# Reordering the opening of a fused conditional-mix, LoRA and base-projection kernel

**Trace summary.** One profiled execution on the slowest core, in us unless ns is written; L12 is line 12 of the kernel. 1 busy time (PEld: TensorE's weight loads), 2 busy tenths in 40 slices (PEclk: granted clock), 3 DMA queues, 4 the chain that ended last, 5 costly groups with the idle time before them and its releaser, 6 DMA issues.

```text
span 115.3 us, 2085 instructions
## 1 busy us (share of the span) xinstructions
PE 111.2 (96%) x690; PEld 98.9 (86%) x690; DVE 61.5 (53%) x202; ACT 27.0 (23%) x72; POOL 18.0 (16%) x72
## 2 busy tenths in 40 slices
PE   6989999999999999999999999999999999999990
PEld 6979888889898988989898888989898898988890
DVE  2167996726265382726547282644728264563651
ACT  4089143104021210402121030312113040211110
POOL 3706787002020200202020020200000000000000
DMA  2999999302020110202010020202002020200214
GB/s 67 313 340 351 299 386 385 139 0 94 0 97 0 40 51 0 91 0 97 3 63 28 0 91 0 96 4 86 5 0 91 0 95 2 91 0 0 91 38 144
DMA packets 6171, 10.60 MB, mean 92 GB/s; under 512 B 658, under 2 KB 1426, under 8 KB 6162
## 3 DMA queue, kind: packets, MB, share of 16 engines
q1 hardware_dynamic: 6160, 10.48, 26.2%
q10 hardware_dynamic: 2, 0.00, 0.0%
HBM read 6.28 MB, written 4.19 MB: 91 GB/s over the span
## 4 chain that ended last, share of the span: by engine, by line
PE 96%; ACT 1%; DVE 0%; issue 0%
PE out_ps L435 13%; PE out_ps L437 13%; PE out_ps L448 13%; PE yT_ps L405 12%; PE hl_ps L418 7%; PE out_ps L469 7%; PE hl_ps L422 6%; PE out_ps L471 6%; PE hl_ps L426 6%; PE out_ps L473 6%; PE gT_ps L479 3%; PE gT_ps L459 3%; ACT y_hi L226 1%; ACT hl_w_hi L248 1%; DVE result L337 0%
## 5 line engine op out<-in xcount | busy, mean ns | idle before, releaser
L435 PE MATMUL out_ps<-base_w_hi,y_hi 128*128 128x512 f32 (+1 forms) x68 | 25.6, 380 | 0.0
L437 PE MATMUL out_ps<-base_w_hi,y_lo 128*128 128x512 f32 (+1 forms) x68 | 25.5, 379 | 0.0
L330 DVE TENSOR_TENSOR result<-out_ps,x_all 128x512 f32<-128x512 f32 x15 | 10.4, 690 | 26.9 <-PE out_ps L473 26.8
L192 POOL COPY blocks<-mix_w 32x32 f32 x62 | 14.4, 233 | 51.0 <-PE yT_ps L405 46.5
L226 ACT CAST y_hi<-yT_ps 128x512 fp32r<-128x512 f32 x15 | 8.8, 588 | 55.0 <-PE yT_ps L405 55.0
L282 DVE TENSOR_TENSOR y_lo<-yT_ps,y_hi 128x512 fp32r<-128x512 f32 x15 | 10.4, 691 | 14.2 <-ACT y_hi L226 14.2
L448 PE MATMUL out_ps<-base_w_lo,y_hi 128*128 128x512 f32 (+1 forms) x68 | 17.4, 380 | 0.0
L405 PEld LDWEIGHTS yT_ps<-blocks,x_all 128*128 128x128 f32 x120 | 15.9, 195 | 1.1
L405 PE MATMUL yT_ps<-blocks,x_all 128*128 128x128 f32 x120 | 16.0, 278 | 0.0
L418 PE MATMUL hl_ps<-hl_w_hi,y_hi 128*128 128x252 f32 x64 | 14.1, 301 | 0.4 <-ACT hl_w_hi L248 0.4
L437 PEld LDWEIGHTS out_ps<-base_w_hi,y_lo 128*128 128x128 f32 x68 | 12.8, 188 | 2.0
(11 more groups left out here) (43 smaller groups left out, 102.7 us busy)
## 6 DMA issues: line engine op xcount, KB each, us to landing
x_all<-x SPq DMA_DIRECT2D x16, 256.0 KB, 8.2
out<-result SPq DMA_DIRECT2D x15, 256.0 KB, 2.0
base_w<-base_wT SPq DMA_DIRECT2D x4, 256.0 KB, 5.3
hl_w<-hl_wT SPq DMA_DIRECT2D x2, 252.0 KB, 4.8
lb<-lora_b SPq DMA_DIRECT2D x1, 448.0 KB, 7.8
out<-result SPq DMA_DIRECT2D x2, 128.0 KB, 1.7
mix_w<-mix_weights SPq DMA_DIRECT2D x1, 64.0 KB, 1.9
cond<-condition ACTq DMA_DIRECT2D x1, 0.2 KB
```

The source lines that it names most:

```text
L192: last = nc.gpsimd.tensor_copy(blocks[own, g % BLOCK_BUFS, own], mix_w[:, bass.ds(picks[b], 1), :].rearrange("p a d -> p (a d)"))
L435: nc.tensor.matmul(out_ps[bank][:, cols], y_hi[i][:, k, :], base_w_hi[:, k, cols], start=(k == 0), stop=False)
L437: nc.tensor.matmul(out_ps[bank][:, cols], y_lo[i][:, k, :], base_w_hi[:, k, cols], start=False, stop=False)
```

**Old kernel.**

| what | before |
|---|---|
| profiled execution, its own time | 117.05 us |
| span of the profile | 115.3 us |
| TensorE (PE) busy | 111.2 us, 96% |
| VectorE (DVE) busy | 61.5 us, 53% |
| ScalarE (ACT) busy | 27.0 us, 23% |
| GpSimd (POOL) busy | 18.0 us, 16% |
| granted TensorE clock, every stretch | 1.00 |
| mix_w, from issue (0.74 us) to landing | 1.9 us |
| LoRA-A halves, issued 2.59 to 3.54 us, to landing | 4.7 to 4.9 us |
| LoRA-B low half on VectorE | starts 15.01 us, takes 1.23 us |

**Computes.**

```python
# x (64, 32, 512); condition (64,); weights (16, 32, 32)
W = weights[condition]
y = einsum('bct,bcd->bdt', x, W)            # the mix, one 32x32 matrix per batch
xf = y.reshape(2048, 512)
base = xf @ base_W.T                        # 512 x 512
logits = xf @ gate_W.T                      # 28 experts
top_vals, top_idx = top_k(logits, 2)        # softmax over the two
h = einsum('nd,erd->ner', xf, lora_A)       # 28 experts x rank 8
h = h * (gate_full * 2.0)[:, :, None]
return x + (base + einsum('ner,eor->no', h, lora_B)).reshape(x.shape)
```

**Modification.** x0 leaves first on its queue and `mix_w` goes out on ScalarE's queue behind `condition`. LoRA-A is loaded ahead of x2. There are 24 idle products. TensorE runs the two high-weight terms of group 0's LoRA-A product ahead of the third mix and its low-weight term behind it; ScalarE and VectorE split LoRA-A ahead of y of group 1, and ScalarE casts the first base part ahead of y of group 2. VectorE makes all four low parts of the base weights, and GpSimd goes on placing blocks. The scratch tile `second` moves from SBUF into the unused columns of the LoRA-A bank in PSUM.

```diff
-WARM_UP = 32
+WARM_UP = 24
...
 # sync
-            sp.dma_start(mix_w[:], mix_weights).then_inc(mix_w_loaded, 16)
             load_x(0)
             load_x(1)
-            load_x(2)
             load_hl(0)
             load_hl(1)
+            load_x(2)
...
 # gpsimd
-            pool.wait_ge(blocks_placed, 3)
-            for k in range(POOL_LO):
-                pool.wait_ge(base_w_hi_ready, k + 1)
-                nc.gpsimd.tensor_tensor(base_w_lo[:, k, :], base_w[:, k, :], base_w_hi[:, k, :].bitcast(F32),
-                                        ALU.subtract).then_inc(base_w_lo_pool_ready, 1)
-            pool.wait_ge(base_w_lo_pool_ready, POOL_LO)
...
 # scalar
             act.dma_start(cond[:], cond_row).then_inc(cond_loaded, 16)
+            act.dma_start(mix_w[:], mix_weights).then_inc(mix_w_loaded, 16)
...
             mixed_hi(0)
-            mixed_hi(1)
             hl_w_split(0)
             hl_w_split(1)
+            mixed_hi(1)
+            base_w_split(0)
             mixed_hi(2)
-            for k in range(TC - 1):
+            for k in range(1, TC - 1):
                 base_w_split(k)
             gate_ratio(0)
             base_w_split(TC - 1)
...
 # vector
-                nc.vector.tensor_scalar(second[:], expert[:], top_atf[:, 1:2], ratio[:], ALU.is_equal, ALU.mult
+                second = hl_ps[g % 2][:, HL_END:HL_END + E]
+                nc.vector.tensor_scalar(second, expert[:], top_atf[:, 1:2], ratio[:], ALU.is_equal, ALU.mult
...
             mixed_lo(0)
-            mixed_lo(1)
             hl_w_split(0)
             hl_w_split(1)
+            mixed_lo(1)
             top_two(0)
             mixed_lo(2)
             gating(0)
-            base_w_split(2)
-            base_w_split(3)
+            for k in range(TC):
+                base_w_split(k)
             top_two(1)
...
 # tensor
+            def project_on_lo(g):
+                hl, i = hl_ps[g % 2], g % Y_BUFS
                 for k in range(TC):
                     if g == 0 and k % 2 == 0:
                         pe.wait_ge(hl_w_lo_ready, k // 2 + 1)
                     last = nc.tensor.matmul(hl[:, 0:HL], y_hi[i][:, k, :], hl_w_lo[:, k, :], start=False,
                                             stop=(k == TC - 1))
                 last.then_inc(hl_done, 1)
...
             mix(0)
             mix(1)
+            project_on_hi(0)
             mix(2)
-            project(0)
+            project_on_lo(0)
             project(1)
```

More of the change, by code:

```diff
@@ L34, in mixed_lora_ffn @@
     HALF = D_OUT // 2
-    assert T % P == 0 and EK <= P and HL <= 512 and D_OUT <= 512 and TC == 4 and BATCHES == 4 and GROUPS > 4
+    assert T % P == 0 and EK <= P and HL + E <= 512 and D_OUT <= 512 and TC == 4 and BATCHES == 4 and GROUPS > 4
     x_g = x.rearrange("(g p) t -> g p t", p=P)
@@ L83, in mixed_lora_ffn @@
         norm = sb("norm", [P, 1])
-        second = sb("second", [P, E])
         gate = sb("gate", [P, E])
@@ L106, in mixed_lora_ffn @@
         base_w_hi_ready = sem("base_w_hi_ready")
-        base_w_lo_pool_ready = sem("base_w_lo_pool_ready")
-        base_w_lo_dve_ready = sem("base_w_lo_dve_ready")
+        base_w_lo_ready = sem("base_w_lo_ready")
         lb_hi_ready = sem("lb_hi_ready")
@@ L139, in mixed_lora_ffn @@
         LAST = GROUPS - 1
-        POOL_LO = 2
+        HL_END = 512 - E
         left, right = slice(0, HALF), slice(HALF, D_OUT)
@@ L308, in gating @@
                 dve.wait_ge(second_ready, g + 1)
-                nc.vector.scalar_tensor_tensor(gate[:], expert[:], top_atf[:, 0:1], second[:],
+                nc.vector.scalar_tensor_tensor(gate[:], expert[:], top_atf[:, 0:1], second,
                                                ALU.is_equal, ALU.add).then_inc(gate_ready, 1)
@@ L349, in base_w_split @@
                 nc.vector.tensor_tensor(base_w_lo[:, k, :], base_w[:, k, :], base_w_hi[:, k, :].bitcast(F32),
-                                        ALU.subtract).then_inc(base_w_lo_dve_ready, 1)
+                                        ALU.subtract).then_inc(base_w_lo_ready, 1)
             pick_regs = [dve.alloc_register(f"dve_pick{b}") for b in range(BATCHES)]
@@ L407, in mix, with project_on_hi @@
                 last.then_inc(mixed, 1)
-            def project(g):
+            def project_on_hi(g):
                 hl, i = hl_ps[g % 2], g % Y_BUFS
@@ L428, in project @@
                 last.then_inc(hl_done, 1)
+            def project(g):
+                project_on_hi(g)
+                project_on_lo(g)
             def base_on_hi(g, bank, cols=slice(0, D_OUT)):
@@ L443, in base_on_lo @@
                     if g == 0:
[L444 to L447, removed]
+                        pe.wait_ge(base_w_lo_ready, k + 1)
                     last = nc.tensor.matmul(out_ps[bank][:, cols], y_hi[i][:, k, :], base_w_lo[:, k, cols],
```

**Predicted.** TensorE, busy for 96% of the span, was taken to bound the kernel. The sum was -0.25 us with 0.05 given back, for 117.0 us, 8 times in 10 between 116.4 and 117.7.

**Effect.** New time over old: 1.0075, so slower.

The change makes the kernel slower: 118.39 us, the median of 7 runs (117.19 to 118.99), against 117.21 us for the kernel before (7 runs of the same session, 116.84 to 117.83). The ratio is 1.0075 with a 95% interval of 1.0042 to 1.0108. The executions of the changed kernel fall into two kinds: one of the seven took 117.19 us, the other six 118.23 to 118.99. The profiled one is of the six; the quick one left no trace.

The account below looks back on a forecast made before the run.

Parts of the forecast that it names:

- the mixing weights land at about 3.2 to 3.5 us: Opening: the mixing weights leave ScalarE's queue about 0.5 us later than before and land at about 3.2 to 3.5 us.
- 0.3 us earlier: Start of the first mix: estimated 0.3 us earlier than before, with the four first blocks standing at about 4.0 us.
- my range: Whole kernel: 116.4 to 117.7 us, 8 times in 10, around a forecast of 117.0 us.
- the first two mixes keep their 2.11 us: First two mixes on TensorE, behind the warm-ups: they take 2.11 us, with TensorE two mixes in at about 6.2 us.
- the way to slower: First mixes: low clock plus VectorE 1 us late delays LoRA-B about 0.7 us, to 117.9 us; slower overall given 0.16.
- a granted clock of 1.00: TensorE over the kernel: taken as granted clock 1.00, with TensorE busy for 96% of the span.
- my short wait: Between the 24 warm-ups and the first mix: a short wait that the warm-ups no longer fill; no size stated.
- The gap ahead of the first LoRA-A product: The 0.45 us gap moves rather than goes: LoRA-A lands about 1 us earlier, yet TensorE waits for its cast.
- two mixes in at about 6.2: TensorE has finished two mixes at about 6.2 us, then waits for LoRA-A's cast until about 6.8 us.
- the cast that I had end at 6.8 us: Before the first LoRA-A product: TensorE waits for the cast until about 6.8 us, and a little for its second half.
- VectorE: Two more low halves, 2 x 0.69 us, make it about 0.6 us later; 1.1 us of slack hides nearly all.
- The second gate term: First group on VectorE: most of the 1.16 us taken by `second` beside GpSimd's subtractions is lost (mean 0.58 of three).

**Why the prediction was wrong.**

**The main cause.** The mixing weights came late and the warm-up was too short to wait for them, so the first two mixes ran at TensorE's lower clock level. With both parts alone on the old kernel the ratio is 1.0169; with either one undone in the changed kernel it is 0.9989 (weights first again, none of ten executions above 117.8 us) or 1.0001 (32 products again, the median of ten executions 117.33 us). With the weights late, TensorE ran out of idle products at 3.73 us, before the clock had risen, stood still until 5.38 us, and then ran the first two mixes with weight loads of 333 ns instead of 192, 3.45 us instead of 2.11, until the trace records the full clock from 8.37 us on. The Trainium skill, in "TensorE: Matmul & The Clock Gate" (Part 1), calls the low clock the default state that activity releases, and the moment of release variable from run to run. The traces agree that it varies: the full clock begins at 3.87 us in the one trace of the old kernel with both parts and at 8.37 us in that of the changed kernel, though both had 24 products that ended at 3.73 us.

The loss is one that an execution has or has not. Six of seven executions of the changed kernel took over 118.2 us, as did four of five of the old kernel with both parts and three of ten with 32 products again. Of the kernel before it was one of 45, and none of ten each with the weights first again, with 40 products, and of the old kernel with 24 products alone.

**The first step that failed: the mixing weights land at about 3.2 to 3.5 us.** They landed at 4.58 us. I moved the old 1.9 us from issue to landing to the new queue and counted only the later issue. On the old queue the weights had gone out first, with nothing ahead of them. On the new one they travelled beside x0, x1 and LoRA-A and took 3.29 us. With the other queue held back after x0 they took 2.31 us. The Trainium skill says in "DMA: Bandwidth & Descriptors" (Queues, rings and completion order) that the two queues use the same 16 DMA engines, which take turns between them by packets; the 3.29 and 2.31 us agree. So the first mix came 0.79 us later, where I had 0.3 us earlier. By itself this would have left the time in my range: with 32 or 40 products and weights as late the kernel took 117.33 and 117.64 us in the median, because the new order gives most of the late start back.

**The second step that failed: the first two mixes keep their 2.11 us.** They took 3.45 us, and these 1.34 us put the time out of the range. I named a low clock as the way to slower, but only together with a late VectorE, priced both at 0.7 us, to 117.9 us, and gave them little weight. The price stood in the trace before: its first three weight loads took 333 ns and started 0.21 us apart, the later ones 192 ns and 0.11 us apart, so the clock was still low when 32 products had ended. For the 16 loads of the two mixes that makes up to 1.6 us, an estimate from these rows. The prediction went by a granted clock of 1.00, which in the kernel before stands for a trace without clock records. Nor was my short wait known to be harmless. My numbers make it 0.55 us (a first mix 0.3 us before 4.58, at 4.28 us, behind products that end at 3.73 us): 0.26 and 0.28 us did no harm with the weights first, 0.68 us in one run with the later loads held back ended in slow mixes, and nothing between was tried.

**The gap ahead of the first LoRA-A product.** I said that it moves rather than goes, with the base product 0.25 us earlier. With the weights late it closed entirely, and the stretch behind the mixes became 0.81 us shorter, because LoRA-A had the time to arrive. With the weights first again the gap was there and larger: 1.34 us of waiting for the casts, and no gain that can be measured (0.9989, 0.9958 to 1.0021). So the mechanism was right and the gain was not: I counted LoRA-A 1 us earlier, and ahead of x2 its halves landed 0.8 and 0.4 us earlier (6.48 and 7.55 us for 7.25 and 7.99), too late for the product to run there. My "two mixes in at about 6.2" was 0.2 us short by my own terms (4.28 and 2.11 make 6.39); the cast that I had end at 6.8 us hid it.

**VectorE.** I expected it 0.6 us later, hidden by its slack. Its gated low half was ready 0.6 us ahead of the LoRA-B product where it had been 1.1 us, so it lost about 0.5 us, all hidden. The second gate term fell from a mean of 584 to 302 ns, as said, because the one instruction of 1.16 us is gone; the others took about 0.3 us before as well. Whether that one was slow because of GpSimd's subtractions beside it or because of its scratch tile in SBUF was not tried, since the change does away with both. Neither moved the time: TensorE has no wait from the first mix to the end.

**What stays open.** What decides when the clock rises in an execution. Where products or mixes ran on without a long pause, the records begin at 4.35, 4.35 and 4.40 us, and weight loads put the rise at about 5.0 us (the kernel before) and 5.1 us (40 products). Where TensorE stood still from 3.73 us on, it rose at 3.87 us in one trace, at 8.37 us in another and at about 10.2 us in a third (the later loads held back). The runs do not show what divides these three. Nor was the 0.4 us that remains over the old landing time divided between x0 and ScalarE's queue.

**What to carry to other kernels.**

A small load that the first real work waits for belongs at the head of the queue that starts first; on another queue it shares the engines with everything sent beside it, so its old landing time does not move with it. Idle products that warm TensorE should last until the real work can start: when a load is moved, look at both ends of that stretch together, and take products away only when the wait behind them is short in the trace. Price the clock from the durations of one instruction early and late in the trace, not from the clock row alone. Run such a kernel many times before judging it, since the time at which the clock rises differs between executions.

**What the runs showed that was not expected.**

The granted clock reads 1.00 in every slice, also where the same weight load takes 333 ns instead of 192 and the mixes 3.45 us instead of 2.11. The row counts a stretch without a clock record as full. Of the eight traces five have records, and in each the first begins between 3.87 and 8.37 us; in the three in which it falls among the mixes, the weight loads reach 192 ns within 0.1 us of it. The other three have none.

Standing still does not by itself bring the low clock. With the clock risen before they started, the mixes were quick after 0.70 us behind 32 products and after 1.29 us behind 24; they were slow after 1.65 and 0.68 us behind 24, where it had not yet risen.
